# Expert layers with blocks of two widths: 16 of 512 slots and 7 of 256, in place of 23 of 512

**Profiler page.** How to read it: one execution, slowest core, us unless ns; L and a number is a source line. 1 busy time by engine, 2 the same in 40 slices (tenths; PEclk the granted TensorE clock), 3 DMA queues, 4 the chain that set the end, 5 groups by cost and what they waited for, 6 DMA issues and landing times. The chain is left out here.

```text
span 1787.7 us, 21759 instructions
## 1 busy us (share of the span) xinstructions
PE 1195.9 (67%) x6598; PEld 955.6 (53%) x6598; DVE 1239.1 (69%) x2452; ACT 791.2 (44%) x1588; POOL 877.6 (49%) x756
## 2 busy tenths in 40 slices
PE   3619993068787878886449990056647799965664
PEld 2517883056666666665438870034433688853443
DVE  4726773577787777755527764489955899947994
ACT  3408884445555455443248874133335122113331
POOL 3743765243333333314727663046531888934563
PEclk9999997578878788775579995578868899986887
DMA  5874773100000000000257743000000011110001
GB/s 149 270 247 163 247 246 108 36 1 1 0 0 0 0 0 0 0 1 23 95 183 248 247 160 106 12 0 0 1 8 1 0 24 23 24 24 0 0 1 47
DMA packets 75309, 120.59 MB, mean 67 GB/s; under 512 B 28784, under 2 KB 52192, under 8 KB 68320
## 3 DMA queue, kind: packets, MB, share of 16 engines
q1 hardware_dynamic: 63168, 98.93, 17.2%
q0 software_dynamic: 9984, 20.73, 3.3%
q10 hardware_dynamic: 2080, 0.02, 0.1%
HBM read 79.79 MB, written 39.85 MB: 67 GB/s over the span
## 5 line engine op out<-in xcount | busy, mean ns | idle before, releaser
L815 POOL DMA_INDIRECT moe_z<-moe_arena x184 | 203.6, 1107 | 150.2 <-DVE moe_arena L790 107.5
L783 DVE TENSOR_TENSOR moe_rounded<-moe_arena,moe_rounded 128x512 fp32r<-128x512 f32 x184 | 130.0, 706 | 62.2 <-ACT moe_arena L751 56.0
L628 POOL DMA_INDIRECT moe_xg<-moe_arena,route_idx x128 | 124.2, 970 | 63.6 <-issue 37.2
L1585 POOL TENSOR_TENSOR ssm_l_aul<-ssm_upto,ssm_l_al 128x1024 fp32r<-128x1024 f32 x32 | 89.3, 2808 | 96.5 <-DVE ssm_l_al L1463 96.5
L2135 POOL TENSOR_TENSOR attn_v<-attn_e,attn_qkvw 128x1024 f32<-128x1024 f32 x64 | 112.3, 1787 | 27.4 <-PE attn_sum L2163 14.2
L751 ACT ACTIVATE moe_arena<-moe_banks,moe_w 128x512 f32<-128x512 f32 x184 | 125.2, 683 | 0.0
L1746 PE MATMUL fp_g_ps<-fp_wg,fp_xqt 128*128 128x352 f32 x128 | 71.7, 652 | 66.0 <-DVE fp_h L1871 54.4
L2163 PE MATMUL attn_sum<-attn_v,const_ident 128*128 128x256 f32 x512 | 115.2, 381 | 0.7
L750 ACT ACTIVATE moe_rounded<-moe_banks,moe_w 128x512 fp32r<-128x512 f32 x138 | 95.2, 690 | 41.6 <-PE moe_banks L703 27.9
L2163 PEld LDWEIGHTS attn_sum<-attn_v,const_ident 128*128 128x128 f32 x512 | 95.6, 190 | 15.7 <-POOL attn_v L2135 3.7
L1348 ACT ACTIVATE ssm_l_w<-ssm_l_d 128x512 f32<-128x512 f32 x96 | 57.4, 598 | 85.0 <-PE ssm_l_d L1217 60.8
(11 more groups left out here) (332 smaller groups left out, 3976.5 us busy)
## 6 DMA issues: line engine op xcount, KB each, us to landing
moe_w<-moe_wpack SPq DMA_DIRECT2D x46, 1032.0 KB, 5.2
moe_arena<-moe_xg SPq DMA_DIRECT2D x46, 264.0 KB, 4.7
moe_wpack<-moe_rounded SPq DMA_DIRECT2D x8, 1024.0 KB, 4.8
moe_arena<-moe_z SPq DMA_DIRECT2D x16, 512.0 KB, 3.8
moe_xg<-moe_arena SPq DMA_DIRECT2D x24, 264.0 KB, 5.0
moe_arena<-in_L_ffn_w_dram SPq DMA_DIRECT2D x16, 256.0 KB, 5.7
moe_z<-moe_arena POOLq DMA_INDIRECT x184, 3.5
moe_xg<-moe_arena,route_idx POOLq DMA_INDIRECT x128
```

The source lines that it names most:

```text
L628: nc.gpsimd.indirect_dma_start(m.xg[:, :], bass.IndirectOffsetOnAxis(ap=idx[:, j, i:i + 1], axis=0), rows[:, j, i, :], None).then_inc(m.sc ...
L783: nc.vector.tensor_tensor(hl[:, i, :], h[:, i, :], hh[:, i, :].bitcast(FP32), ALU.subtract).then_inc(m.hl_ready, 1)
L815: nc.gpsimd.indirect_dma_start(m.z[:, :], bass.IndirectOffsetOnAxis(ap=xb[:, b % XBUFS, i, D:D + 1].bitcast(INT32), axis=0), orow[:, b % O ...
L1585: nc.gpsimd.tensor_tensor(aul[:, t, :, :], m.upto[:, :].unsqueeze(1).broadcast_to([P, HEADS, P]), al[:, t, :].bitcast(FP32).unsqueeze(2).b ...
```

**Starting point.**

| | before |
|---|---|
| median of three runs | 1789.48 us |
| the profiled execution | 1789.43 us |
| span of its profile | 1787.7 us |
| busy: TensorE, VectorE, GpSimd, ScalarE | 67%, 69%, 49%, 44% |
| mean granted TensorE clock | 0.818 |
| first expert layer: its blocks on TensorE | from about 137 to 287 us |
| second expert layer: its blocks on TensorE | from about 920 to 1070 us |

**Reference program.**

```python
def _moe_forward(x, gate_w, gate_b, w1, b1, w2, b2, ln_g, ln_b):   # x: (16, 256, 128), already layer-normed
    logits = (x @ gate_w + gate_b) / TEMP
    topk_vals, topk_idx = jax.lax.top_k(logits, TOP_K)             # 2 of 8 experts
    keep = jax.nn.one_hot(topk_idx, E, dtype=jnp.bool_).any(-2)
    gate_probs = jax.nn.softmax(jnp.where(keep, logits, -jnp.inf), axis=-1)
    h = jax.nn.gelu(jnp.einsum('bsd,edf->bsef', x, w1) + b1, approximate=False)   # F = 512
    expert_out = jnp.einsum('bsef,efd->bsed', h, w2) + b2
    out = jnp.einsum('bse,bsed->bsd', gate_probs, expert_out)
    ...                                                            # layer norm of out
x = x + 0.5 * expert layer; x + state-space layer; x + 0.5 * expert layer
x = x + 0.5 * fp4 layer;    x + attention;         x + 0.5 * fp4 layer
```

**Patch.** The number of blocks of a layer stays 23. Sixteen have 512 slots, as before; seven have 256. They run in the order 0, 1, 16, 2, 3, 17, ...: after every second full block comes a half one, up to the seventh, and two full ones come last. Every instruction of a half block works on 256 columns or two row tiles instead of 512 and four; its weights are loaded whole. The table counts for each expert its pieces of 256 rows and its pairs of pieces; pairs go to full blocks, single pieces and what is left go to the half ones. The table takes 29 linked steps in place of 9. The unused blocks' rows shrink: of the padding stores of fixed place, four instead of eight remain, and with them one round in the first layer (`next_pads(2)` at its last chunk). Set-up makes seven constant rows in place of four.

```diff
-NB = PAIRS_ALL // CW + E - 1
+HW = CW // 2
+FULL, HALF = PAIRS_ALL // CW, E - 1
+NB = FULL + HALF
+TAIL = E
+SLOTS = [s for i in range(FULL) for s in ([i, FULL + i // 2] if i % 2 and i // 2 < HALF else [i])]
+WIDTH = [CW if s < FULL else HW for s in SLOTS]
-EXTRA = 2 * PADS
+EXTRA = PADS
@@ routing, sync
-                if e in (1, E - 1):
-                    first = 0 if e == 1 else PADS
-                    for i in range(first, first + PADS):
+                if e == 1:
+                    for i in range(EXTRA):
@@ routing, vector: tables()
-            ch = Chain(dve, m.dve_tab, 9 * layer)
+            ch = Chain(dve, m.dve_tab, 29 * layer)
...
+            ch.link(nc.vector.tensor_tensor(odd[:, :], every, pairs, ALU.subtract))
...
+            ch.link(nc.vector.tensor_tensor(mine_row[:, :, :], mine[:, :, :], at_odd[:, :].unsqueeze(1).broadcast_to(over_tail), ALU.mult))
+            ch.link(nc.vector.tensor_tensor(mine_of[:, :, :], mine[:, :, :], m.index[:, :].unsqueeze(1).broadcast_to(over_tail), ALU.mult))
+            ch.link(nc.vector.tensor_reduce(taken[:, :], mine[:, :, :], AX.X, ALU.add))
...
-                if c in (4, CHUNKS - 1):
-                    next_pads(1 if c == 4 else 2)
+                if c == 4:
+                    next_pads(1)
@@ blocks
-            sp.dma_start(xb[:, b % XBUFS, :, :], blocks[ds(at, 1)].rearrange("n p t d -> (n p) t d")).then_inc(m.x_in[b % XBUFS], 16)
+            sp.dma_start(xb[:, b % XBUFS, 0:width // P, :], m.xg[ds(at, width), :].rearrange("(p t) d -> p t d", p=P))\
+                .then_inc(m.x_in[b % XBUFS], 16)
...
-            for i in range(CT):
+            for i in range(WIDTH[b] // P):
                 done = nc.tensor.transpose(tin[:, i * P:(i + 1) * P], xb[:, b % XBUFS, i, 0:D], k.ident[:, :])
...
-            nc.tensor.matmul(bank, hi, xth[:, u, :], start=True, stop=False)
+            nc.tensor.matmul(bank, hi, xth[:, u, cols], start=True, stop=False)
...
-            nc.scalar.activation(h[:, i, :], bank, ACT.Gelu, bias=bias).then_inc(m.h_ready, 1)
+            nc.scalar.activation(h[:, i, cols], bank, ACT.Gelu, bias=bias).then_inc(m.h_ready, 1)
...
-            for i in range(CT):
+            for i in range(WIDTH[b] // P):
                 nc.gpsimd.indirect_dma_start(m.z[:, :], ...)
```

More of the change, by code:

```diff
@@ L93 @@
 PAIRS_ALL = TOP * TILES * P
-NB = PAIRS_ALL // CW + E - 1
+HW = CW // 2
+UNITS_ALL = PAIRS_ALL // HW + E - 1
+FULL, HALF = PAIRS_ALL // CW, E - 1
+NB = FULL + HALF
+TAIL = E
 REGION = TILES * P // CW + 1
-PAD_BLOCKS = NB - PAIRS_ALL // CW
+SLOTS = [s for i in range(FULL) for s in ([i, FULL + i // 2] if i % 2 and i // 2 < HALF else [i])]
+WIDTH = [CW if s < FULL else HW for s in SLOTS]
 XROW = D + 4
@@ L109 @@
 PADS = 4
-EXTRA = 2 * PADS
+EXTRA = PADS
 PAD_ROUNDS = ((EXTRA + E) // PADS - 1, E // PADS - 1)
+assert EXTRA * CW >= (E - 1) * HW
 class Carver:
@@ L161, in moe_place @@
     m.before, m.ones = sb("before", [P, P]), sb("ones", [P, P])
-    m.prefer, m.region, m.steps, m.order = (sb(n, [P, w]) for n, w in (("prefer", E), ("region", E), ("steps", E), ("order", NB)))
+    m.prefer, m.region, m.index, m.steps, m.order, m.half, m.turn = (
+        sb(n, [P, w]) for n, w in (("prefer", E), ("region", E), ("index", E), ("steps", 2 * E), ("order", NB), ("half", HALF), ("turn", TAIL)))
     m.eps = sb("eps", [P, 1])
@@ L203, in moe_consts @@
         tp = ps("tp", [P, E * FC + E])
-        line = sb("line", [P, 3 * E + NB], INT32)
+        line = sb("line", [P, 5 * E + NB + HALF + TAIL], INT32)
+        parts = []
+        for to in (m.prefer, m.region, m.index, m.steps, m.order, m.half, m.turn):
+            at = parts[-1][1].stop if parts else 0
+            parts.append((to, slice(at, at + to.shape[1])))
+        raw = [line[:, where] for to, where in parts]
         sem = {n: nc.alloc_semaphore(name=f"moe_setup_{n}") for n in ("pool", "bt", "line")}
@@ L221, in _ @@
                 nc.gpsimd.memset(m.biases[:, :, FC + 1:], 0.0).then_inc(m.bias_set, 1)
[L222 to L225, removed]
+                nc.gpsimd.iota(raw[0], pattern=[[-1, E]], base=E, channel_multiplier=0).then_inc(sem["line"], 1)
+                nc.gpsimd.iota(raw[1], pattern=[[REGION * CW, E]], base=0, channel_multiplier=0).then_inc(sem["line"], 1)
+                nc.gpsimd.iota(raw[2], pattern=[[1, E]], base=0, channel_multiplier=0).then_inc(sem["line"], 1)
+                nc.gpsimd.iota(raw[3], pattern=[[HW, 2], [CW, E]], base=0, channel_multiplier=0).then_inc(sem["line"], 1)
+                nc.gpsimd.iota(raw[4][:, 0:FULL], pattern=[[1, FULL]], base=0, channel_multiplier=0).then_inc(sem["line"], 1)
+                nc.gpsimd.iota(raw[4][:, FULL:NB - 1], pattern=[[1, HALF // 2], [0, 2]], base=FULL, channel_multiplier=0).then_inc(sem["line"], 1)
+                nc.gpsimd.iota(raw[4][:, NB - 1:], pattern=[[1, 1]], base=FULL + HALF // 2, channel_multiplier=0).then_inc(sem["line"], 1)
+                nc.gpsimd.iota(raw[5][:, 0:HALF - 1], pattern=[[0, HALF // 2], [HW, 2]], base=0, channel_multiplier=0).then_inc(sem["line"], 1)
+                nc.gpsimd.iota(raw[5][:, HALF - 1:], pattern=[[1, 1]], base=0, channel_multiplier=0).then_inc(sem["line"], 1)
+                nc.gpsimd.iota(raw[6], pattern=[[-1, TAIL]], base=TAIL, channel_multiplier=0).then_inc(sem["line"], 1)
                 pool.wait_ge(sem["pool"], 1)
@@ L232, in _ @@
             def _(dve):
[L233 to L236, removed]
+                dve.wait_ge(sem["line"], 10)
+                for to, where in parts:
+                    nc.vector.tensor_copy(to[:, :], line[:, where])
                 dve.wait_ge(m.small, 6 * 16)
@@ L298, in load_block_weights @@
 def load_block_weights(m, t, engine, b):
-    e = engine.value_load(t.tab[0:1, NB + b:NB + b + 1], min_val=0, max_val=E - 1)
+    at = NB + SLOTS[b]
+    e = engine.value_load(t.tab[0:1, at:at + 1], min_val=0, max_val=E - 1)
     engine.dma_start(t.w[:, b % WBUFS, :].bitcast(FP32), m.wpack[ds(e, 1)].rearrange("n p w -> (n p) w")).then_inc(m.w_in[b % WBUFS], 16)
@@ L317, in moe_route @@
     where, idx = sb("where", [P, TOP, TILES]), sb("idx", [P, TOP, TILES], INT32)
-    count, over, blocks, last, gap = (sb(n, [P, w]) for n, w in
-                                      (("count", E), ("over", E * E), ("blocks", E), ("last", E), ("gap", E)))
+    count, over, blocks, odd, last, last_odd, gap, at_odd = (sb(n, [P, w]) for n, w in (
+        ("count", E), ("over", 2 * E * E), ("blocks", 2 * E), ("odd", E), ("last", E), ("last_odd", E), ("gap", E), ("at_odd", E)))
     beyond, jump, ahead = sb("beyond", [P, NB, E]), sb("jump", [P, NB, E]), sb("ahead", [P, 2, NB])
+    row, owner = sb("row", [P, NB]), sb("owner", [P, NB])
+    mine, mine_row, mine_of = (sb(n, [P, TAIL, E]) for n in ("mine", "mine_row", "mine_of"))
+    taken, odd_row, odd_of, drop = (sb(n, [P, TAIL]) for n in ("taken", "odd_row", "odd_of", "drop"))
     dd, ex, den = (sb(n, [P, TILES]) for n in ("dd", "ex", "den"))
@@ L560, in tables @@
             nc.vector.tensor_tensor(t.tab[:, 2 * NB:], count[:, :], m.region[:, :], ALU.add).then_inc(m.tab_ready, 1)
[L561 to L566, removed]
+            more = over[:, :].rearrange("p (k e j) -> p k e j", k=2, j=E)
+            ch.link(nc.vector.tensor_tensor(more, count[:, :].unsqueeze(1).unsqueeze(3).broadcast_to([P, 2, E, E]),
+                                            m.steps[:, :].rearrange("p (k j) -> p k j", j=E).unsqueeze(2).broadcast_to([P, 2, E, E]), ALU.is_gt))
+            ch.link(nc.vector.tensor_reduce(blocks[:, :].rearrange("p (k e) -> p k e", e=E), more, AX.X, ALU.add))
+            every, pairs = blocks[:, 0:E], blocks[:, E:]
+            ch.link(nc.vector.tensor_tensor(odd[:, :], every, pairs, ALU.subtract))
+            ch.link(nc.vector.tensor_tensor_scan(last[:, :], m.ones[:, 0:E], pairs, 0.0, ALU.mult, ALU.add))
+            ch.link(nc.vector.tensor_tensor_scan(last_odd[:, :], m.ones[:, 0:E], odd[:, :], 0.0, ALU.mult, ALU.add))
+            ch.link(nc.vector.tensor_scalar(gap[:, :], pairs, -1.0, float(REGION), ALU.mult, ALU.add))
+            ch.link(nc.vector.scalar_tensor_tensor(at_odd[:, :], pairs, float(CW), m.region[:, :], ALU.mult, ALU.add))
             over_blocks = [P, NB, E]
@@ L573, in tables @@
             ch.link(nc.vector.tensor_reduce(ahead[:, 1, :], beyond[:, :, :], AX.X, ALU.add))
-            assert ch.n == 9
-            nc.vector.tensor_tensor(t.tab[:, 0:NB], ahead[:, 0, :], m.order[:, :], ALU.add)
-            nc.vector.tensor_scalar(t.tab[:, NB:2 * NB], ahead[:, 1, :], float(E - 1), None, ALU.min).then_inc(m.tab_ready, 1)
+            ch.link(nc.vector.tensor_tensor(row[:, :], ahead[:, 0, :], m.order[:, :], ALU.add))
+            ch.link(nc.vector.tensor_scalar(row[:, :], row[:, :], float(CW), None, ALU.mult))
+            ch.link(nc.vector.tensor_tensor(row[:, FULL:], row[:, FULL:], m.half[:, :], ALU.add))
+            ch.link(nc.vector.tensor_scalar(owner[:, :], ahead[:, 1, :], float(E - 1), None, ALU.min))
```

(74 more changed lines are left out.)

**After the run.** The edit saved 2.8% of the run time.

| | before | after |
|---|---|---|
| median | 1788.95 us (4 runs, 1786.13 to 1790.49) | 1736.59 us (4 runs, 1733.14 to 1739.70) |
| the profiled execution | 1789.43 us | 1733.61 us |
| span of its profile | 1787.7 us | 1731.8 us |
| busy: TensorE, VectorE, GpSimd, ScalarE | 67%, 69%, 49%, 44% | 66%, 70%, 49%, 44% |
| mean granted TensorE clock | 0.818 | 0.820 |

The ratio of the times is 0.9716, 95% interval 0.9690 to 0.9743: 52.4 us faster.

What follows compares the result with a forecast made beforehand. The prediction took TensorE, never idle in the steady expert blocks, as the bound. From 1789.5 us it took 39 us for half blocks and 5 us around them, giving 1745.5; it predicted 1746 us, range 1733 to 1762.

Steps and rivals of the forecast that it cites:

- TensorE sets the stage: Steady expert blocks: TensorE never rests, 40.00 us busy of 40 at clock 1.00, 6.4 us per block.
- A half block saves 2.8 us, 39 in all: Seven half blocks per expert layer: between 2.2 us at least and 3.2 by exact halving; 2.8 taken, 14 times.
- ScalarE's slack takes up its share: Half blocks: ScalarE's instruction falls from 683 to perhaps 480 ns, about 4 us in all; full blocks' slack absorbs the excess.
- The weights, loaded whole for a half block, do not bind: Half blocks; rival: 1 MB weight loads or ScalarE's fixed cost keep 6.4 us, giving 1799 us; chance of slower 0.03.
- Ahead of the blocks: Table before each layer's blocks: 5 us longer; first layer some 3 us ahead through a dropped wait, second loses about 3.
- The drain behind the last block: After each expert layer's last block: gains about 2 us per layer, a half block being among the last three.
- The sum of what lies around the blocks: Tables ahead of the blocks and drains behind them, both expert layers: together a gain of 5 us.

**Why the prediction was right, and where its terms were off.**

Forecast were 1746 us, from 39 us for the narrower blocks and 5 us for what lies around them; measured were 1736.59 us. The main cause of the outcome is TensorE's columns in the seven half blocks of each expert layer. With the full width put back in both layers and everything else of the change kept, the kernel took 1778.5 us instead of 1736.6: 41.9 us. With it put back in one layer it took 1760.3 us (the second) and 1759.7 us (the first). Those kernels put the width back on all engines and in the row loads; that TensorE is the one that counts is read from the traces.

- **TensorE sets the stage.** Right. In a steady window of the first expert layer it was busy 40.00 us of 40 at clock 1.00 before and is so after, with 227 instructions in place of 201. Because nothing else came to bind, nearly all of the cut in columns was paid out.
- **A half block saves 2.8 us, 39 in all.** The mechanism was right, the size a little low: 20.8 and 20.6 us fell in the two stretches of matmuls, 2.96 us per half block. The forecast took its lower bound, 2.2 us, from the durations of single matmuls, 400 ns at 512 columns and 307 ns at 256, and settled between that and exact halving, 3.2 us. The 307 ns came from another stage, the state-space layer, under a mean granted clock of 0.75; in the half blocks, at clock 1.00, a matmul of 256 columns took 279 ns. And durations overlap. The starts are 233 ns apart at 512 columns and 117 ns at 256, so 24 matmuls save 24 x 0.116 = 2.8 us, and four transposes at about 0.09 us (0.36 us for four, from the start of a group to the next matmul) add 0.4: 3.1 us as an estimate, against the 2.96 measured.
- **ScalarE's slack takes up its share.** Right. Its instruction takes 692 ns at 512 columns and 474 ns at 256 (480 was forecast). Seven of those, an intake copy of 416 and an eviction of 495 ns make 4.2 us in a half block, more than TensorE's 3.4 us (6.4 less 2.96), and still TensorE had no idle time in the steady window, as ScalarE has about 34.5 of 40 us to do.
- **The weights, loaded whole for a half block, do not bind.** They were the forecast's strongest way to a slower kernel, at 1799 us. The DMA share in the blocks rose from 0.70 to 0.80 and the rate from 241 to 279 GB/s over the same 60 us, and TensorE was busy for all of it. The figure of 1799 us also charged the longer table in full twice, against the forecast's own step in which the first layer makes up for it.
- **Ahead of the blocks.** Right in kind. The table grew by 4.6 us (5 forecast). In the first layer a wait of 7.84 us fell away with the dropped padding round, and the first up matmul came 2.6 us earlier (3 forecast). In the second it came 1.6 us later, counted from the start of the table; 3 were forecast, so this term was off by nearly half. Most of the longer table hides behind the scatters, which are still the last thing the row loads wait for, by 0.7 us, where they were last by 2.5 us before.
- **The drain behind the last block.** 2.1 and 1.9 us shorter (2 each forecast).
- **The sum of what lies around the blocks.** By the forecast's own terms, 3 gained, 3 lost and twice 2 gained, it is 4 us and not 5. The traces have 2.6 - 1.6 + 2.1 + 1.9 = 5.0 us. That the 5 came out is luck: a slip of the sum met a loss that was put too high.
- **What the sum did not have.** Two things. VectorE's wait for TensorE's sequencer, between the last add to x of an expert layer and the next layer's first step, is 1.1 us shorter behind both expert layers (7.18 to 6.05 us and 8.60 to 7.46 us); the reason is not shown. And the state-space layer, unchanged, took 539.6 us before and 529.1 after in the profiled executions, with 1.1 us of that wait in it, under a mean granted clock of 0.75 and 0.77. In four other kernels with the change (the width put back in both layers, in the first, in the second; a pause of 25 us ahead of the state-space layer, not counted) it took 534.5 to 538.1 us. Two executions that do the same work up to there, the kernel after and the one with the full width in the second layer alone, had 529.1 and 534.5 us, so 5.4 us of the 10.5 are no more than one execution differs from another. Whether the rest answers to the shorter layer ahead is not settled. Of the 9.4 us between forecast and time, 2.4 are the half blocks, put too low, and 2.2 the two waits; the rest is of the size of the variation from one execution to the next and is not shared out further.

By medians, 41.9 us are the columns, and 8.4 us lie between the kernel before and the one with the full width put back. Against the trace of the kernel before, the trace of that one has 2.9 us at the start, 2.6 and 2.5 us in the two drains and twice 1.1 us in the waits behind the expert layers, and it loses 1.7 us at the second table: 8.5 us together. These two profiled executions differ by 7.2 us, so the agreement is no closer than executions vary.

**What to carry to other kernels.**

Where TensorE never rests, price a matmul by the distance between starts and not by its duration: here the duration fell by a third and the distance by half. In this kernel padding that only covers uneven groups was worth cutting finer because the fixed part of a piece, here a whole load of weights and some 0.26 us per ScalarE instruction (692 ns at 512 columns, 474 at 256), fits into the slack of the full pieces between which the small ones are placed; look for that slack first. When a control table gets longer, look what else stands in front of the same wait: in one layer a dropped wait paid for it, in the other most of it hid behind the scatters and 1.6 us were paid.

**What was unexpected of the hardware.**

The granted clock of a stage can differ between two executions that do the same work at the same time: 0.88 and 0.82 over 75 us of the state-space layer, with 483 and 450 TensorE instructions done. The times of the kernel before spread over 16.7 us in 13 runs (1776.43 to 1793.13), and those of the kernel with the full width put back over 12.6 us in 10; the traces, one per kernel, show no such spread in the expert layers, whose stretches of matmuls at full width are 151.7 to 151.9 us in all six cases.
